# Moving two subtractions per head from VectorE to GpSimd, and one mask per head from ScalarE to VectorE, in a graph-attention kernel

### What is the reference?

```python
for h in range(8):
    Wx = layernorm(x) @ Ws[h] + Wb[h]                       # 1250 x 64
    s = Wx[dst] @ a_w[h, :64] + Wx[src] @ a_w[h, 64:] + a_b[h]
    s = leaky_relu(s, 0.2)
    alpha = segment_softmax(s, dst)                         # over the edges of a target
    outs.append(segment_sum(alpha[:, None] * Wx[src], dst))
x = x + concat(outs)
```

### Which lines change?

GpSimd makes the low halves of the values of heads 1 to 7 and the differences of heads 0 to 6; VectorE keeps the first low halves and the last difference. VectorE makes two of a head's ten masks itself (tiles 3 and 7 instead of tile 5), ScalarE eight.

```diff
-BY_ACT = (0, 1, 2, 3, 4, 6, 7, 8, 9)
-AT_VALUE, AT_WEIGH, AT_NUMER, AT_LOW = 2, 4, 6, 7
+BY_ACT = (0, 1, 2, 4, 5, 6, 8, 9)
+AT_VALUE, AT_WEIGH = 2, 4
...
             nc.gpsimd.partition_all_reduce(cs, asmax, P, bass.bass_isa.ReduceOp.max).then_inc(sem("cs_ready"), 1)
+
+            def low(h):
+
+                g.wait_ge(sem("v_hi"), h + 1)
+                nc.gpsimd.tensor_tensor(VP[:, :, 1, h, :, :], vtmp.rearrange("p b t f -> p t b f"), VP[:, :, 0, h, :, :],
+                                        ALU.subtract).then_inc(sem("v_lo"), 1)
+
+            def numer(h):
+
+                g.wait_ge(sem("raw_made"), 4 * (h + 1))
+                nc.gpsimd.tensor_tensor(nacc[:, :, h, :], raw[h % 2][:, :, 0, :], raw[h % 2][:, :, 1, :], ALU.subtract).then_inc(sem("nacc_made"), 1)
+
+            for h in range(1, H):
+                low(h)
+                numer(h - 1)
...
                 for m in range(len(BY_ACT)):
                     mask(h, m)
-                    if m == 4 and h + 1 < H:
+                    if BY_ACT[m] == 4 and h + 1 < H:
                         hi(h + 1)
...
-            def low(h):
-
-                v.wait_ge(sem("v_hi"), h + 1)
-                V.tensor_tensor(VP[:, :, 1, h, :, :], vtmp.rearrange("p b t f -> p t b f"), VP[:, :, 0, h, :, :],
+            def first_low():
+
+                v.wait_ge(sem("v_hi"), 1)
+                V.tensor_tensor(VP[:, :, 1, 0, :, :], vtmp.rearrange("p b t f -> p t b f"), VP[:, :, 0, 0, :, :],
                                 ALU.subtract).then_inc(sem("v_lo"), 1)
 
             def weigh(h):
 
+                if h >= 2:
+                    v.wait_ge(sem("nacc_made"), h - 1)
                 v.wait_ge(sem("acc_done"), h + 1)
...
-            def numer(h):
-
-                v.wait_ge(sem("raw_made"), 4 * (h + 1))
-                V.tensor_tensor(nacc[:, :, h, :], raw[h % 2][:, :, 0, :], raw[h % 2][:, :, 1, :], ALU.subtract).then_inc(sem("nacc_made"), 1)
+            def last_numer():
+
+                v.wait_ge(sem("raw_made"), 4 * H)
+                V.tensor_tensor(nacc[:, :, H - 1, :], raw[(H - 1) % 2][:, :, 0, :], raw[(H - 1) % 2][:, :, 1, :],
+                                ALU.subtract).then_inc(sem("nacc_made"), 1)
...
-            low(0)
+            first_low()
...
-                    if s == AT_NUMER and h:
-                        numer(h - 1)
-                    if s == AT_LOW and h + 1 < H:
-                        low(h + 1)
             weigh(H - 1)
-            numer(H - 1)
+            last_numer()
```

### What does the profiler show before the change?

The page is one execution under the profiler, slowest core; times in us unless marked ns, Lnnn a source line. Parts: engine busy times, 40 slices in busy tenths (PEclk is TensorE's granted clock), DMA queues, the critical chain, the costliest instruction groups (busy, mean ns, idle before and its releaser), DMA issues.

```text
span 554.9 us, 12137 instructions
## 1 busy us (share of the span) xinstructions
PE 498.3 (90%) x4639; PEld 373.0 (67%) x4640; DVE 467.2 (84%) x915; ACT 348.0 (63%) x684; POOL 68.5 (12%) x84
## 2 busy tenths in 40 slices
PE   1979999987589999999889899997999999999995
PEld 1857777766478888889767654443456686777662
DVE  7899999878799999995889858997687787997771
ACT  5466666656889999996566452343454458866820
POOL 3000000000000000000000020213324520321232
PEclk9999999998799999999999989999999999999999
DMA  7960000002011111102000059000001027976111
GB/s 170 355 230 1 2 1 2 2 2 99 1 31 67 51 48 50 50 1 79 1 1 2 1 155 389 6 0 2 2 2 60 39 79 268 375 251 212 61 54 52
DMA packets 25306, 45.14 MB, mean 81 GB/s; under 512 B 6961, under 2 KB 7205, under 8 KB 25248
## 3 DMA queue, kind: packets, MB, share of 16 engines
q1 hardware_dynamic: 23264, 39.16, 20.7%
q0 software_dynamic: 1952, 5.18, 2.5%
q10 hardware_dynamic: 32, 0.01, 0.0%
HBM read 33.23 MB, written 11.95 MB: 81 GB/s over the span
## 4 chain that ended last, share of the span: by engine, by line
PE 41%; DVE 37%; issue 9%; DMA 5%; ACT 4%; POOL 3%; ACTq 0%; POOLq 0%; DVEq 0%
PE bank L1431 7%; PE bank L1495 6%; PE bank L1457 5%; PE bank L1502 5%; DVE work L1114 4%; PE bank L1818 4%; PE bank L1597 3%; PE bank L1610 3%; DVE st L882 2%; DMA aux<-xperm_scratch 2%; PE bank L1409 2%; POOL row L506 2%; DVE rings L1114 2%; DMA out<-aux 2%; PE bank L1789 2%
## 5 line engine op out<-in xcount | busy, mean ns | idle before, releaser
L977 DVE TENSOR_TENSOR big<-mid 128x1536 f16<-128x1536 f16 (+1 forms) x100 | 92.5, 978 | 1.9 <-PE bank L1502 1.9
L1495 PE MATMUL bank<-big 128*128 128x160 f16 x552 | 75.8, 252 | 2.0 <-DVE big L977 2.0
L1597 PE MATMUL bank<-big,work 128*128 128x130 f16 x1080 | 66.8, 223 | 8.8 <-DVE work L1114 8.8
L1597 PEld LDWEIGHTS bank<-big,work 128*128 128x128 f16 x1080 | 63.5, 99 | 11.0 <-DVE work L1114 5.4
L1495 PEld LDWEIGHTS bank<-big 128*128 128x128 f16 x552 | 54.6, 113 | 3.2 <-DVE big L977 2.7
L680 ACT ACTIVATE mid<-aux,small 128x1280 f16<-128x1280 f32 x36 | 47.3, 1349 | 0.7 <-DVE work L1114 0.4
L1610 PE MATMUL bank<-big,mid 128*128 128x260 f16 x400 | 47.1, 275 | 0.1
L1694 PE MATMUL bank<-mid 128*128 128x512 f16 x200 | 47.2, 379 | 0.0
L579 ACT ACTIVATE mid<-bank 128x160 f32 x92 | 27.8, 303 | 30.0 <-PE bank L1502 28.9
L1457 PE MATMUL bank<-big,rings 128*128 128x512 f16 x120 | 44.2, 380 | 0.1
L1610 PEld LDWEIGHTS bank<-big,mid 128*128 128x128 f16 x400 | 38.2, 96 | 7.5 <-issue 0.3
(11 more groups left out here) (321 smaller groups left out, 1104.0 us busy)
## 6 DMA issues: line engine op xcount, KB each, us to landing
big<-in_L_ffn_W SPq DMA_DIRECT2D x10, 1024.0 KB, 13.9
mid<-in_L_ffn_W SPq DMA_DIRECT2D x6, 1024.0 KB, 13.4
xperm_scratch<-work SPq DMA_DIRECT2D x1, 5753.0 KB, 20.6
aux<-thr_scratch SPq DMA_DIRECT2D x8, 640.0 KB, 3.8
aux<-xperm_scratch SPq DMA_DIRECT2D x8, 523.0 KB, 4.3
row<-in_x SPq DMA_DIRECT2D x1, 2304.0 KB
aux<-in_L_gnn_Ws SPq DMA_DIRECT2D x4, 256.0 KB, 4.5
work<-in_L_gnn_W SPq DMA_DIRECT2D x1, 1024.0 KB, 5.9
```

The source lines that it names most:

```text
L977: return V.tensor_tensor(out.rearrange("p c (v two) -> p c v two", two=2), values.rearrange("p (v two) -> p v two", two=2).unsqueeze(1).to ...
L1495: mm(count_bank(base, k)[:, 0:RW], L_ring[:, slot, k * CH + j, :], R_ring[:, slot, k * CH + j, :], start=j == 0, stop=False)
L1597: ins = mm(acc_region(h, t), weighted[i % NC][:, t * P:(t + 1) * P], VP[:, s, part, h, :, :].rearrange("p b f -> p (b f)"), start=False, s ...
```

### How long did it take before?

| | |
|---|---|
| time of three runs | 555.37, 556.03, 559.71 us; median 556.03 us |
| span of the profiled execution | 554.9 us |
| busy in the whole span | TensorE 498.3, VectorE 467.2, ScalarE 348.0, GpSimd 68.5 us |
| head stage, 155.00 to 257.94 us | VectorE 99.38 of 102.94 us busy, ScalarE 96.04, TensorE 94.87, GpSimd 0.00 |
| mean granted clock of TensorE | 0.983 of full speed |

### What was expected?

VectorE was taken to bound the head stage. Stops by GpSimd's subtractions +13.4 us, own masks +5.8 us, less 2 to 3 us in the last head: +16 us, 572 us, range 560 to 582.

### Faster or slower?

The edit cost 2.5% of the run time.

The changed kernel takes 571.56 us (median of four runs, 569.25 to 573.0), the kernel before 557.0 us beside it; the ratio is 1.0252 with a 95% interval from 1.0224 to 1.0281. The prediction was 572 us.

A forecast was written before the change was run, and what follows sets the result against it.

The forecast's parts named there:

- VectorE sets the pace of the head stage: Head stage: VectorE runs one instruction behind the other, a head repeats after 13.28 us, TensorE waits 0.80 us per head.
- The second tile that VectorE masks itself costs 0.73 us per head: Head stage, VectorE: masking a tile takes 1.46 us against a multiply's 0.73 us; eight times 0.73 us, +5.8 us.
- GpSimd's difference starts only when weigh has ended, and the low halves queue behind it, so neither runs beside weigh: Head stage, GpSimd: only weigh, reading PSUM, might run beside the subtractions, but they start after it; no separate size.
- GpSimd's subtractions stop VectorE for their whole length, 4.1 us per head: Head stage: each GpSimd subtraction halts VectorE's two-operand instructions throughout; seven heads of 4.1 - 2.18 us, +13.4 us.
- Some 2 to 3 us come back in the last head: End of the head stage: 2 to 3 us less, because the last head's masks had been ready ahead of TensorE.
- The other side, about 550 us if the subtractions ran beside VectorE freely: Head stage: subtractions do not stop VectorE, TensorE bounds each head, about 550 us; over 1% faster had chance 0.08.

### Why was the prediction right, and which of its terms were not?

The main cause of the slowdown, shown: the subtractions on GpSimd stop VectorE. In the changed kernel each of the 14 moved subtractions stops one VectorE instruction; a steady head has two that are 1.10 and 2.38 us longer than their like, 3.48 us, where the two moved subtractions had cost VectorE 2.18 us. With the subtractions moved alone the kernel was 9.3 us slower, with the masks moved alone 5.0 us; the whole change cost 14.6 us (571.56 against 557.0 us). GpSimd subtractions of the same sizes added to the kernel before, with nothing waiting for them in this stage, made it 19.6 us slower, some of it by a lower granted clock of TensorE behind its waits for VectorE; fills on GpSimd of 3.8 us per head, which only write, made no difference (ratio 1.001, 0.9979 to 1.0041). That it is the reading of SBUF by which a subtraction stops VectorE follows from this contrast and was not tested apart from the computing.

- *VectorE sets the pace of the head stage.* Right: a head lasted 13.28 us from weigh to weigh and lasts 15.32 us now, and the change in VectorE's own instructions gives the same sum, 13.28 - 2.18 + 0.73 + 3.48 = 15.31 us.
- *The second tile that VectorE masks itself costs 0.73 us per head.* Right: with the masks alone a head took 14.01 us and the kernel 5.0 us more (562.62 against 557.62 us); forecast were 5.8 us less something at the end.
- *GpSimd's difference starts only when weigh has ended, and the low halves queue behind it, so neither runs beside weigh.* Right: a weigh ended at 232.90 us, the difference is on record from 232.97 us and the low halves from 235.54 us.
- *GpSimd's subtractions stop VectorE for their whole length, 4.1 us per head.* The mechanism was right and the term too large: 3.48 us were stopped, while the two are on record for 2.61 and 3.82 us, waiting included. The term was scaled from the 1.16 us that a subtraction of 512 elements is on record; the VectorE instruction beside that one was 0.77 us longer than usual (0.93 against 0.16 us). Seven heads of 3.48 - 2.18 us are 9.1 us where 13.4 us had been forecast, and the subtractions moved alone made the kernel 9.3 us slower (566.89 against 557.62 us).
- *Some 2 to 3 us come back in the last head.* Too large as well: about 1.1 us came back. TensorE's last wait for VectorE in the head stage ended at 243.17 us before the change and at 255.41 us after it, and from there to the end of its last weighted tile it took 14.64 us in both, with no wait on record. So of VectorE's additional work only what lies behind that point cost nothing: one mask of 0.73 us and one difference of 1.10 - 0.75 = 0.35 us. Ahead of the last weigh VectorE waited 3.23 us for TensorE before the change, 2.64 us after it. In the rows, L1597 and L1611 are TensorE's multiplications with the weighted tiles, L1085 and L1102 are weigh. Before:

```profile
243.17 2.44 PE L1597 MATMUL bank<-big,work 128*128 128x130 f16 x40 [0.80 <-DVE work L1114]
...
255.38 2.43 PE L1597 MATMUL bank<-big,work 128*128 128x130 f16 x40
257.94 1.71 DVE L1085 TENSOR_TENSOR aux<-bank,small 128x390 f32<-128x390 f32 x4 [3.23 <-PEq L1602]
```

After:

```profile
255.41 2.44 PE L1611 MATMUL bank<-big,work 128*128 128x130 f16 x40 [1.80 <-DVE work L1132]
...
267.62 2.43 PE L1611 MATMUL bank<-big,work 128*128 128x130 f16 x40
270.25 1.71 DVE L1102 TENSOR_TENSOR aux<-bank,small 128x390 f32<-128x390 f32 x4 [2.64 <-PEq L1616]
```

- With the measured sizes the sum is 9.1 + 5.8 - 1.1 = 13.8 us. In the two profiled executions the stretch from VectorE's values of the second head to its last weigh went from 105.56 us (152.38 to 257.94 us) to 119.46 us (150.79 to 270.25 us), 13.9 us more. The medians lie 14.6 us apart; the runs of each kernel are spread over some 4 us.
- Forecast were 16 us on 556.03 us, measured 14.6 us on 557.0 us. The two misses were of opposite sign, +4.3 us (13.4 against 9.1) and 1 to 2 us (2 to 3 us against 1.1 us to come back). That they partly cancelled, and that the time of the kernel before was 1 us higher beside the changed one, is luck: the total of 572 us came closer to 571.56 us than its terms did to theirs.
- *The other side, about 550 us if the subtractions ran beside VectorE freely.* It did not happen, for the stops above. The kernel in which they would run freely wasn't made; that fills run freely shows only that GpSimd's writing would not have been in the way.

That VectorE might just have waited for later results from GpSimd is ruled out as the main cause: VectorE had no idle time in the steady heads (15.32 us busy of 15.32 us from 215.89 to 231.21 us); its instructions were longer, not later.

The Trainium skill, "SBUF — State Buffer", section "Who interferes with whom", says that a VectorE instruction with two SBUF inputs contends with a GpSimd instruction that reads SBUF and not with one that only writes it. The runs here agree on both halves: 3.48 us of stops per head beside subtractions, none beside fills. The trace of the kernel before had shown it in small already: a VectorE instruction of one element took 0.93 us, until a GpSimd subtraction of 1.16 us ended, and elsewhere, with GpSimd idle, it took 0.16 us:

```profile
267.79 0.16 DVE L900 SCALAR_TENSOR_TENSOR nm<-mv,rs 128x1 f32<-128x1 f32 x1
```

Weigh, which takes its sums from PSUM, was never longer than 1.71 us in any of these kernels.

### What carries over to other kernels?

Before work is moved from VectorE to GpSimd, ask what VectorE runs meanwhile: if those are instructions with two SBUF operands, the moved instruction can come back as a stop, and here 2.18 us taken off VectorE came back as 3.48 us. Look in the trace of the kernel at hand for a VectorE instruction that is several times its usual length beside a GpSimd one; one such row carried this forecast. Work for GpSimd that only writes SBUF cost a busy VectorE nothing here.

### What did the hardware show that was not expected?

GpSimd does not simply take its turn when the running VectorE instruction ends. In the kernel with added subtractions one of 650 elements is on record for 13.02 us, from 238.07 us, while a whole head of VectorE instructions passed it at normal length (0.81, 0.82, 1.50 us); in other heads the like is on record for 2.63 us. In the changed kernel the difference is on record for 2.61 us, multiplies of 0.81 us pass it, and then it stops VectorE for 1.10 us only.

Five of the added subtractions are on record for 12 to 15 us, and their ends have something in common. Two end while VectorE runs weigh (one at 251.09 us, beside a weigh from 249.58 to 251.27 us), and these stop nothing. Two end 1.21 us behind a weigh, having stopped the instruction after it by 1.1 us. The fifth ends behind an idle gap of 0.33 us on VectorE. So the subtractions that waited for a weigh cost less (0 and 1.1 us) than those in a head in which five VectorE instructions in a row were stopped (up to 1.37 and 2.75 us); but others got in without weigh or gap, and what lets one in was not tested.

The Trainium skill, "SBUF — State Buffer", section "SBUF: two separate sides", has it that whichever starts first gets the shared ports for its whole instruction and the other blocks until it is done. The stops agree with it; the 13.02 us fit only if the subtraction got the ports long after its record began, which is not shown directly. For reading a profile: a GpSimd instruction's length beside a busy VectorE holds its waiting too, so its price is read from VectorE's rows, not from its own.
